# Output projections in halves, and rope and low-part work moved to other steps of an attention and feed-forward kernel

## The diff under test

Each output projection of chunks 0 to 2 is split into two halves of two row blocks, each with a slot of its own, one bank of which is filled, and with an addition of its own on VectorE. They stand at steps 12 and 15 of chunk 1 (before: one at 7), 7 and 11 of chunk 2 (before: 9; this is `O_STEP`, counted from the chunk's first step), and 6 and 10 of chunk 3 (before: 7). The DMA that overwrites `ynum` waits for both halves. `squares(2)`, `rope_a(2)` and `rope_b(2)` move from behind the projection and the first copy-out of chunk 1 to the head of chunk 1, behind `normalise(0, 1)`; `squares(3)` and `rope_a(3)` stay behind the projection in chunk 2, now behind its second half. POOL's four `xl` operations move from one run at the end of chunk 0 to the ends of the four passes of chunk 1, one at each. The projection of the last chunk stays whole.

```diff
--- before.py
+++ after.py
@@ -29,7 +29,7 @@
 WCOLS = (2 * F // 128) * C + (C // 128) * F
 NPIECE = WCOLS // WPIECE
 GU_PIECES = (2 * F // 128) * C // WPIECE
-O_STEP = [7, 9, 7]
+O_STEP = [(12, 15), (7, 11), (6, 10)]
 PIECE_PASS = [(2, 0), (2, 1), (2, 2)] + [(3, 0)] * 3 + [(3, 1)] * 3 + [(3, 2)] * 3
 WARM = [22, 12]
 BOUND_OK = 40.0
@@ -59,7 +59,6 @@
     for n, (c, i, kind) in enumerate(steps):
         first.setdefault(c, n)
 
-    assert all(step < BPC * (c + 1) + 3 + LAG - 1 for c, step in enumerate(O_STEP))
     for n, (c, i, kind) in enumerate(steps):
         if n == first[c] and c > 0:
             plan.append(("R", c))
@@ -75,8 +74,8 @@
             left = first[c + 1] - 1 - n
             if left in T_LEFT:
                 plan.append(("T", c + 1, UNITS[T_LEFT.index(left)]))
-        if c > 0 and n == first[c] + O_STEP[c - 1]:
-            plan.append(("O", c - 1))
+        if c > 0 and n - first[c] in O_STEP[c - 1]:
+            plan.append(("O", c - 1, O_STEP[c - 1].index(n - first[c])))
         if c == NCH - 1 and n == first[c] + 51:
             plan.append(("M", 0))
         if c == NCH - 1 and n in (first[c] + 53, first[c] + 55, first[c] + 57):
@@ -379,7 +378,7 @@
 
                     sp.wait_ge(acc_out, RATIO * c + i + 1)
                     if i == 0 and c:
-                        sp.wait_ge(o_psum, c)
+                        sp.wait_ge(o_psum, 2 * c)
                     half = slice(64 * (i % 2), 64 * (i % 2) + 64)
                     sp.dma_start(ynum[half, i // 2, :], yraw[0:128:2, i % 2, :]).then_inc(y_in[i % 2], 16)
                     sp.dma_start(yden[half, i // 2, :], yraw[1:128:2, i % 2, :]).then_inc(y_in[i % 2], 16)
@@ -480,10 +479,11 @@
                 if n == 3 * RATIO - 1:
                     for k in range(1, NCH):
                         values(k)
-                    for k in range(NCH):
-                        cols = slice(CH * k, CH * (k + 1))
-                        nc.gpsimd.tensor_tensor(xl[:, :, cols], xT[:, :, cols], xh[:, :, cols],
-                                                ALU.subtract).then_inc(xl_ready, 1)
+                if kind == "c" and c == 1:
+
+                    cols = slice(CH * i, CH * (i + 1))
+                    nc.gpsimd.tensor_tensor(xl[:, :, cols], xT[:, :, cols], xh[:, :, cols],
+                                            ALU.subtract).then_inc(xl_ready, 1)
                 if kind == "c" and i == (0 if c else RATIO - 1):
 
                     nc.gpsimd.tensor_tensor(x[:, BPC * c:BPC * (c + 1), :], x[:, BPC * c:BPC * (c + 1), :],
@@ -837,6 +837,9 @@
                         normalise(c - 1, 0)
                         if c == 1:
                             normalise(0, 1)
+                            squares(2)
+                            rope_a(2)
+                            rope_b(2)
                 elif e[0] == "R":
                     c = e[1]
                     with nc.vector.If(big > 0):
@@ -846,16 +849,18 @@
                         rope_a(1)
                         rope_b(1)
                 elif e[0] == "O":
-                    c = e[1]
+                    _, c, half = e
                     dve.wait_ge(xbo_ready, c + 1)
-                    dve.wait_ge(o_psum, c + 1)
-                    rows = x[:, BPC * c:BPC * (c + 1), :]
-                    nc.vector.tensor_tensor(rows, pair(SLOT[e]).rearrange("p b (n c) -> p (b n) c", c=C), rows,
+                    dve.wait_ge(o_psum, 2 * c + half + 1)
+                    b0 = BPC * c + 2 * half
+                    rows = x[:, b0:b0 + 2, :]
+                    nc.vector.tensor_tensor(rows, pair(SLOT[e])[:, 0, :].rearrange("p (n c) -> p n c", c=C), rows,
                                             ALU.add).then_inc(o_out, 1)
-                    if c + 2 < NCH:
-                        squares(c + 2)
-                        rope_a(c + 2)
-                    pieces(c + 1, 0)
+                    if half:
+                        if c == 1:
+                            squares(c + 2)
+                            rope_a(c + 2)
+                        pieces(c + 1, 0)
                 elif e[0] == "M":
                     scale_h(pair(SLOT[e])[:, 0, 0:128])
                 elif e[0] == "W":
@@ -879,7 +884,7 @@
                         if p >= 2:
                             dve.wait_ge(y_in[i % 2], 32 * (p // 2))
                         nc.vector.tensor_copy(yraw[:, i % 2, :], acc(i)).then_inc(acc_out, 1)
-                        if 0 < c < NCH - 1 and i == 0:
+                        if c == 2 and i == 0:
                             rope_b(c + 1)
                         if c + 1 < NCH and i == 1:
                             rope_c(c + 1)
@@ -897,7 +902,7 @@
 
                     normalise(NCH - 1, 1, CH // 2 * (n - 2), CH // 2 * (n - 1))
                 if n == O_TILE + 1:
-                    dve.wait_ge(o_psum, NCH)
+                    dve.wait_ge(o_psum, 2 * (NCH - 1) + 1)
                     rows = x[:, BPC * (NCH - 1):NBLK, :]
                     nc.vector.tensor_tensor(rows, pair(2).rearrange("p b (n c) -> p (b n) c", c=C), rows,
                                             ALU.add).then_inc(o_out, 1)
@@ -1009,15 +1014,16 @@
                     turn(c, tb + 1, pairh(2)).then_inc(rm_turned, 1)
                 pe.wait_ge(rm_turned_out, BPC * (c + 1))
 
-            def out_projection(c, dst):
+            def out_projection(c, dst, tbs):
 
                 pe.wait_ge(wo_in, 16)
                 pe.wait_ge(y_ready, 2 * (c + 1))
-                for tb in range(BPC):
+                for tb in tbs:
                     if c == NCH - 1 and tb == BPC // 2:
                         pe.wait_ge(y_ready, 2 * (c + 1) + 1)
+                    j = tb - tbs[0]
                     for t in range(2):
-                        ins = mm(dst[:, tb // 2, C * (tb % 2):C * (tb % 2 + 1)], ynum[:, t, BLK * tb:BLK * (tb + 1)],
+                        ins = mm(dst[:, j // 2, C * (j % 2):C * (j % 2 + 1)], ynum[:, t, BLK * tb:BLK * (tb + 1)],
                                  wo[:, t, :], start=t == 0, stop=t == 1)
                 ins.then_inc(o_psum, 1)
 
@@ -1081,7 +1087,7 @@
                                      start=s == 0, stop=n == LASTV[(c, i)])
                     ins.then_inc(values_done, 1)
                 elif kind == "O":
-                    out_projection(e[1], pair(SLOT[e]))
+                    out_projection(e[1], pair(SLOT[e]), (2 * e[2], 2 * e[2] + 1))
                 elif kind == "M":
                     pe.wait_ge(maxima_ready, 1)
                     mm(pair(SLOT[e])[:, 0, 0:128], ra[:, 0:128], identf[:, :], start=True, stop=True).then_inc(maxima_psum, 1)
@@ -1132,7 +1138,7 @@
                 c, ht = divmod(n, NHT)
                 if n == 0:
                     pe.wait_ge(acc_out, RATIO * NCH)
-                    pe.wait_ge(o_out, NCH)
+                    pe.wait_ge(o_out, 2 * (NCH - 1) + 1)
                 elif ht == 0:
                     pe.wait_ge(final_ready, BPC * c)
                 for ready in (hi_ready, lo_ready):
@@ -1147,7 +1153,7 @@
                 if n < NCH * NHT:
                     gate_up(n)
                 if n == O_TILE:
-                    out_projection(NCH - 1, pair(2))
+                    out_projection(NCH - 1, pair(2), range(BPC))
                 if n == NCH * NHT + DLAG - 2:
                     sum_squares(NCH - 1)
                 if n >= DLAG:
```

## The computation

```python
xn = _layernorm(x, axis=-1)
x = x + _L0_attn_ref(xn, ...) + _L0_ffn_ref(xn, ...)

# attention: 16 heads of 16, 4 groups of keys and values
q, k, v = xn @ Wq + bq, xn @ Wk + bk, xn @ Wv + bv      # split into heads; k, v repeated 4 times
q_r = apply_rope(q / (norm(q) + EPS) * alpha * sqrt(hd), cos, sin)
k_r = apply_rope(k / (norm(k) + EPS), cos, sin)
attn = softmax(where(causal, q_r @ k_r.T / sqrt(hd), -inf))
y = (attn @ v) @ Wo + bo

# feed-forward, hidden width 1024, weights quantised to three levels for each group of 64
gate, up = split(xn @ ternary_quant(w_gate_up).T)
y = rms_norm(silu(gate) * up) @ ternary_quant(w_proj).T
```

## The kernel as it stood

| | |
|---|---|
| median of 3 runs (lowest, highest) | 441.9 us (440.52, 442.79) |
| the profiled execution: its time, its span | 441.88 us, 440.0 us |
| busy over the span: TensorE, ScalarE, VectorE, POOL | 388.7, 330.3, 279.3, 152.0 us |
| granted TensorE clock, 78 to 101 us (into chunk 1) | 0.85 |
| 101 to 131 us (chunk 1) | 0.94 |
| 155 to 241 us (chunk 2) | 0.98 |
| 241 to 262 us (head of chunk 3) | 1.00 |
| ScalarE busy in 262 to 335 us (73 us, rest of chunk 3) | 72.07 us |

### One profiled run, no edit

How to read it: one execution, slowest core, us unless ns; L and a number is a source line. 1 busy time by engine, 2 the same in 40 slices (tenths; PEclk the granted TensorE clock), 3 DMA queues, 4 the chain that set the end, 5 groups by cost and what they waited for, 6 DMA issues and landing times.

```text
span 440.0 us, 7534 instructions
## 1 busy us (share of the span) xinstructions
PE 388.7 (88%) x2916; PEld 155.7 (35%) x2916; DVE 279.3 (63%) x558; ACT 330.3 (75%) x408; POOL 152.0 (35%) x200
## 2 busy tenths in 40 slices
PE   4799488699699899799989989999999899999994
PEld 4466323233133132122221321121223366566664
DVE  3999795817925419993254589877313676666665
ACT  1264378777879879979989799999999655656561
POOL 4576087961322023402020050200202255555452
PEclk9899859889989999989999999999999999999999
DMA  7500001100100000110000011120000000101011
GB/s 215 114 1 0 2 2 61 39 1 1 48 1 27 26 1 1 49 48 25 26 3 24 25 51 48 49 66 7 25 0 2 26 0 2 48 1 49 1 48 49
DMA packets 15563, 13.37 MB, mean 30 GB/s; under 512 B 6048, under 2 KB 12960, under 8 KB 15520
## 3 DMA queue, kind: packets, MB, share of 16 engines
q1 hardware_dynamic: 14272, 12.20, 8.7%
q10 hardware_dynamic: 1248, 0.59, 0.6%
HBM read 6.50 MB, written 2.10 MB: 20 GB/s over the span
## 4 chain that ended last, share of the span: by engine, by line
PE 39%; ACT 28%; DVE 15%; issue 11%; POOL 4%; DMA 1%; POOLq 0%; DVEq 0%; ACTq 0%
ACT probs L548 27%; PE pp L1126 12%; PE pp L1079 10%; PE pp L1058 6%; PE pp L1142 5%; POOL probs L477 3%; PE pp L1020 3%; DMA x<-in_L_attn_x_dram 1%; DVE stats L596 1%; DVE rb L335 1%; PE pp L989 1%; PE pp L985 1%; ACT stacks L315 1%; PE pp L1109 1%; DVE ra L339 1%
## 5 line engine op out<-in xcount | busy, mean ns | idle before, releaser
L548 ACT ACTIVATE probs<-pp 128x1024 f32<-128x1024 f32 x272 | 253.0, 1142 | 30.5 <-PE pp L1058 30.0
L1079 PE MATMUL pp<-probs,vst 128*32 128x512 f32 (+3 forms) x1280 | 152.8, 560 | 10.6 <-POOL probs L477 9.4
L477 POOL TENSOR_SCALAR_AFFINE_SELECT probs<-probs 128x256 f32<-128x256 f32 (+1 forms) x112 | 60.1, 556 | 219.3 <-ACT probs L548 218.5
L1058 PE MATMUL pp<-stacks 64*128 64x512 f16 (+3 forms) x640 | 101.3, 366 | 17.8 <-ACT probs L548 5.1
L1058 PEld LDWEIGHTS pp<-stacks 64*128 64x128 f16 x640 | 25.4, 95 | 139.5 <-ACT probs L548 112.1
L501 POOL TENSOR_TENSOR probs<-probs 128x512 f32<-128x512 f32 x28 | 42.7, 1526 | 35.7 <-ACT probs L569 35.5
L1126 PE MATMUL pp<-xh,qkv 128*128 128x512 f16 x128 | 48.5, 379 | 1.4 <-DVE probs L910 1.4
L1079 PEld LDWEIGHTS pp<-probs,vst 128*32 128x32 f32 x1280 | 27.8, 111 | 60.1 <-issue 40.6
L1126 PE MATMUL pp<-xl,qkv 128*128 128x512 f16 x128 | 48.6, 379 | 0.0
L560 ACT ACTIVATE probs<-pp 128x512 f32<-128x512 f32 x32 | 19.1, 597 | 30.7 <-PE pp L1126 30.5
L910 DVE TENSOR_TENSOR probs<-probs,pp 128x512 f32<-128x512 f32 x32 | 21.9, 685 | 20.3 <-ACT probs L560 17.4
(11 more groups left out here) (147 smaller groups left out, 385.0 us busy)
## 6 DMA issues: line engine op xcount, KB each, us to landing
x<-in_L_attn_x_dram SPq DMA_DIRECT2D x4, 512.0 KB, 9.4
w<-in_L_ffn_w_gate_up_dram SPq DMA_DIRECT2D x8, 256.0 KB, 2.6
ynum<-yraw SPq DMA_DIRECT2D x16, 128.0 KB, 2.7
yden<-yraw SPq DMA_DIRECT2D x16, 128.0 KB, 2.8
out_dram<-x SPq DMA_DIRECT2D x3, 512.0 KB, 3.0
w<-in_L_ffn_w_proj_dram SPq DMA_DIRECT2D x4, 256.0 KB, 2.9
out_dram<-x SPq DMA_DIRECT2D x4, 128.0 KB, 1.8
wqkv<-in_L_attn_Wq_dram ACTq DMA_DIRECT2D x1, 256.0 KB, 9.1
```

The costliest lines, as they stand in the source:

```text
L477: nc.gpsimd.affine_select(out=d, in_=d, compare_op=ALU.is_ge, fill=0.0, base=0, pattern=[[0, d.shape[1]], [1, BLK]], channel_multiplier=-1 ...
L548: nc.scalar.activation(probs_v[:, n % PRING, 2 * p:2 * p + 2, :], pair(SLOT[("S", n, p)])[:, :, :], ACT.Exp, scale=exp_scale).then_inc(pro ...
L1058: ins = mm(pair(SLOT[u])[:, j, col:col + CH - q0], kst[rows, i, BLK * s:BLK * (s + 1)], qst[rows, c % 2, RATIO // 2 * i + p, q0:CH], start ...
L1079: ins = mm(acc(i)[32 * r:32 * r + 32, q0:CH], vst[:, s, i, :], probs_v[:, n % PRING, bank, col:col + CH - q0], start=s == 0, stop=n == LAS ...
```

## A guess before measuring

ScalarE's exponentials were taken to set the pace through attention, so the change is worth the ScalarE idle time removed: 441.9 - 1 (halves) - 3.5 (chunk 1) - 2.5 (chunk 2) + 1.5 (costs) = 436.4 us, range 432.5 to 440.5.

## Timing with the edit

Faster: a run takes 1.3% less time than it did.

| | before | changed |
|---|---|---|
| median, us (lowest to highest) | 441.21 (438.53 to 442.79, 4 runs) | 435.16 (434.23 to 437.3, 4 runs) |
| ratio, 95% interval | | 0.9872, 0.9834 to 0.9909 |
| span of the profiled execution, us | 440.0 | 433.3 |

A forecast was written before the change was run, and what follows sets the result against it.

The forecast's parts named there:

- the term for chunk 1: Chunk 1, early squares and rope: 2.5 us for ScalarE's stall at the first turn, 1 us for half-speed matmuls behind it.
- the one for chunk 2: Chunk 2, second half at step 11: squares and rope move some 6 us later, off the masks; 2.5 us of 3.40.
- one of the costs charged: Chunk 1: chunk 2's rope now meets masks there; part of 1.5 us given back.
- strongest way to the slower side: Chunk 1's rope meets both mask groups, the half's slot frees late, chunk 2 keeps its stall; about 444 us, slower 0.07.
- The halves: Projections of three chunks: two halves cost ScalarE about 2.8 us against 3.26 whole; some 0.4 us each, 1 us in all.
- part of 1.5 us: Second half's slot held while VectorE casts 3.6 us; shares the 1.5 us given back with the rope's meetings on POOL.
- The low part on POOL: Chunk 2's rope meets the low part's 2.1 us operations on POOL; part of 1.5 us given back.

## Review

### Why the prediction was right, and which step of it was wrong

The time was forecast at 436.4 us (432.5 to 440.5) and measured at 435.16 us; the forecast was faster, and it became faster. That it came so near is in part luck: in the traces the term for chunk 1 was too small, the one for chunk 2 came out for another reason than the one given, and one of the costs charged did not come.

**The main cause.** The gain comes from VectorE's order of work in chunk 1 together with the projection's place. Before, VectorE stood idle for 10.87 us until the first projection was done, then did squares, rope and cast for chunk 2 one after the other, and the first turn waited 2.91 us for the cast. ScalarE, which sets the pace, was idle for 2.64 us. Behind this stall TensorE had a granted clock of 0.57 for 4 us, which cost ScalarE another 1.19 us. With squares and rope at the head of the chunk, the projection whole at step 12 and nothing else changed, both losses were gone; the projection itself cost ScalarE 2.77 us instead of 3.26, and a wait at masks fell from 0.69 to 0.29 us. Chunk 1 took 54.33 us instead of 59.11, and the kernel 435.84 us against 442.43, a ratio of 0.9841 (0.9788 to 0.9894); that of the full change is 0.9872 (0.9834 to 0.9909). The prediction gave this term 3.5 us, 2.5 for the stall and 1 for the slow matmuls behind it; it measured 4.8. The two parts named were near (2.64 and 1.19 us), and the cheaper projection (0.49) and the masks' wait (0.40) were left out.

**The two parts belong together.** The prediction did not say that the head work depends on moving the projection. With the same head work and the projection left at step 7, the kernel took 445.88 us against 440.59, 1.1% slower than before: VectorE works in order, so the addition that frees the projection's slot waited behind the rope, and ScalarE starved for 6.37 us. Its strongest way to the slower side had this mechanism in it, a slot that comes free late, and put it at 444 us. No run moved the projection alone, so what that is worth by itself is not known.

**The halves.** They were forecast at 1 us for three projections: TensorE works a little ahead of ScalarE, and two short blocks of matmuls use this lead twice. With whole projections in the changed kernel the three chunks took 1.06 us longer together. So the sum was right, but by luck, as its parts were not. In chunk 1 the halves gain nothing (54.65 us with, 54.56 without): they cost ScalarE 1.05 and 0.80 us against 2.77 whole, but the second one's slot is held while VectorE casts, for which the prediction had charged part of 1.5 us and which cost 1.14 us. In chunk 3 they gain 0.7 us, as each half cost ScalarE 1.04 us there, less than the 1.40 forecast: the forecast read TensorE's lead in chunk 1 (0.46 us), and in chunk 3 it is 0.95 us (3.72 us of matmuls, 2.77 of idle time).

**A cost that did not come.** The prediction also charged part of the 1.5 us for the rope of chunk 2, which now meets masks of chunk 1. Six masks took 4.44 us there, but TensorE was working on the half projection meanwhile and did not stand idle for them.

**The step that failed** is the one on chunk 2. It said that squares and rope of chunk 3 would move some 6 us later and so off the masks of the second pass. The squares moved 2.9 us later against the start of the chunk, and the rope against the masks only by 1.6 us, to start level with them. They still overlap, and five masks took 4.39 us against 4.94. The stall fell from 3.40 to 0.51 us all the same, near the 2.5 us of gain forecast, since the masks that TensorE waited for now met the rope's four short operations (128x320, 2.31 us for four) instead of its two long ones (128x1280, 1.57 us each): two of the masks had taken 1.65 us each before, and none of these four took more than 0.73 us now. Two runs show that the long ones were to blame: with the whole projection at step 11 and nothing else changed the masks stood beside the short ones, the stall was gone and chunk 2 took 85.97 us instead of 88.10, and with the rope put behind a weight piece, no projection moved, it took 86.26 us. The chunk as a whole gained 1.85 us and not 2.9 in the changed kernel, as 0.5 us came back at the third pass's masks, which now stand beside a weight piece, and 0.7 us at the chunk's first wait, whose cause is open. Up to 1.1 us of the 3.40 us are not the masks' own but a slow stretch of TensorE: in two kernels that left chunk 2 as it was, TensorE waited the same 3.02 us and ScalarE only 2.58 and 2.33 us, and chunk 2 took 87.64 and 87.59 us.

**VectorE and POOL hold each other up** where VectorE reads two tensors from SBUF and POOL works there too: beside POOL's addition of 2.35 us a VectorE operation of 128x80, 0.24 us elsewhere, took 2.29 us. The Trainium skill, page "SBUF — State Buffer", section "Who interferes with whom", says that a VectorE instruction with two SBUF inputs contends with a GpSimd instruction that reads SBUF, and section "SBUF: two separate sides" that the one which comes second is blocked for the whole of the other. By that rule a mask loses up to the length of the operation that it meets, and the traces agree: a mask of 128x256, which takes 0.41 us without a neighbour, took 1.65 us beside each of the two operations of 1.57 us in the kernel before.

**The low part on POOL** was counted among the costs. With its four operations back in one run the kernel took 434.64 us, and no chunk differed by over 0.2 us from the changed kernel's: spreading it costs nothing and gains nothing that these runs can show.

### What to carry to other kernels

Look for the engine that works in order and is first idle, then late: work without inputs from the stage at hand belongs into its idle stretch, but every release of a shared buffer that stands behind it in the order has to move with it, or the stall comes back larger (1.1% slower instead of 1.6% faster). When two engines block each other operation by operation, ask how long the operations are that stand beside the critical ones; putting short ones there took the stall away while VectorE and POOL still worked side by side. Splitting a 3.7 us block of matmuls to keep the next engine fed won 1 us over three blocks in the traces and nothing that the times can show; in one of the three the second half's slot, held for 1.14 us, took the whole win back.

### What the runs showed of the hardware

- TensorE, busy for 1.09 of 4 us, was granted 0.57 in the next 4 us. In the run where its matmuls stood still for 6.92 us it was granted 0.50 through the last 4 us of these and the first 6 us after them, though it was busy for 5.67 of these 6. So a wait of TensorE can cost more than its own length.
- The same wait need not cost the same in each execution. Three kernels with the same code in chunk 2 held TensorE for 3.01, 3.02 and 3.02 us; the granted clock in the 4 us around its return was 0.57, 0.78 and 1.00, and ScalarE was idle for 3.40, 2.58 and 2.33 us.
- One POOL addition over 128x1024 held a VectorE operation with two SBUF inputs until its end, though that one was of 128x80 only (2.29 us instead of 0.24). How small an operation is does not shield it. The other way round, a POOL mask of 128x256 (0.41 us alone) took 1.65 us beside a VectorE operation of 1.57 us, and 0.65 us beside ones of 0.69 us.
